# Counting edges by 512-column products, with the row gather let run freely

### What does this kernel compute?

```python
h = (x_flat @ W_gat).reshape(M, HEADS, NUM_EXPERTS)
e = leaky_relu(a_src[src] + a_dst[dst]); e_max = segment_max(e, dst)
ee = exp(e - e_max[dst]); denom = segment_sum(ee, dst)
agg = segment_sum(h[src] * (ee / (denom[dst] + 1e-16))[:, :, None], dst) + b_gat
scores = layernorm(agg).mean(over heads)          # M x 4
w = softmax(top2(scores))
for ei in range(4):
    g = where(topk_i == ei, w, 0).sum(-1)
    out += g * (gelu(x @ W1[ei] + b1[ei]) @ W2[ei] + b2[ei])
```

### What does the change do?

The one-hot of the low digit is stored so that four edges' low digits lie beside each other: one weight load takes 4 x 32 columns and one product multiplies it with the high digits of four edges, 512 columns. A quarter of the result is wanted (edge q with edge q); it is picked by a mask and a sum after the stage. The row gather no longer waits for blocks. The comparison of the list entries moves into the stage in four parts, VectorE copies the digits to PSUM, and the two products up of an expert are issued in pairs into other banks. The bias `b2`, split in three bf16 terms during attention, enters PSUM by one more product per step, and GpSimd's addition goes.

```diff
             def gather(first, last, done):
                 for l in range(first, last):
-                    if l % 2 == 0 and 2 <= l <= 2 * NBLK:
-                        pool.wait_ge(h_ready, l // 2)
                     pool.indirect_dma_start(gath[:, l, :], None, tab, ...).then_inc(done, 16)
...
-            pool.wait_ge(y_done, 8 * NCH)
-            for k in range(4):
-                r = slice(8 * k, 8 * k + 8)
-                pool.tensor_tensor(yb[:, r, :, :], yb[:, r, :, :], b2b[:]...broadcast_to([P, 8, EXP, C]),
-                                   ALU.add).then_inc(biased, 1)
...
-            def up(i, m):
+            def up(i, e):
...
+                for u in range(U):
+                    pe.matmul(ps[:, 4 * (e % 2) + u, :], w1[C * u:C * u + C, e, :], tns[C * u:C * u + C, :],
+                              start=True, stop=True).then_inc(f1_ready, 1)
...
             def down(i, m):
...
+                pe.matmul(ps[:, 2 + m % 2, 0:4 * C], b2_ones[0:96], b2_terms[0:96, e:e + 1, :].broadcast_to([96, 4, C]), start=True, stop=False)
                 for t in range(4):
                     mm = pe.matmul(ps[:, 2 + m % 2, t * C:(t + 1) * C], hid[:, m % 4, t * P:(t + 1) * P], w2[:, e, :],
-                                   start=True, stop=True)
+                                   start=False, stop=(t == 3))
...
             def count(blk, buf, first, last):
                 pe.wait_ge(h_ready, blk + 1)
-                for c in range(HC):
-                    r = slice(LB * (c % 4), LB * (c % 4) + LB)
-                    mm = pe.matmul(ps[r, 7, 0:HB], oh[:, buf, HB:HB + LB, c], oh[:, buf, 0:HB, c],
-                                   start=first and c < 4, stop=last and c >= HC - 4)
+                for c in range(0, HC, 4):
+                    mm = pe.matmul(ps[:, 7, :], ohl[:, buf, c // 4, :, :].rearrange("p m q -> p (m q)"), oh[:, buf, 0:HB, c:c + 4],
+                                   start=first and c == 0, stop=last and c == HC - 4)
                 mm.then_inc(h_used, 1)
...
                 if blk % 16 == 0:
+                    if blk:
+                        v.wait_ge(h_ready, blk)
+                    v.tensor_copy(pdig_w, hl2_w[:, :, blk * HC // 2:blk * HC // 2 + CH // 2]).then_inc(digits_staged, 1)
...
-                for s_, (first, n) in enumerate(((0, HB), (HB, LB))):
-                    ins = v.tensor_tensor(oh[:, buf, first:first + n, :], jp[:, 0:n, :],
-                                          pdig[blk // 16 % 2][:, s_, here]...broadcast_to([P, n, HC]), ALU.is_equal)
+                v.tensor_tensor(oh[:, buf, 0:HB, :], jp, pdig[:, 0, here]...broadcast_to([P, HB, HC]), ALU.is_equal)
+                v.tensor_tensor(ohl[:, buf], jp[:, 0:LB, 0:4]...broadcast_to([P, HC // 4, LB, 4]),
+                                pdig[:, 1, here]...broadcast_to([P, HC // 4, LB, 4]), ALU.is_equal)
...
             def chunk(i):
                 for m in range(16):
+                    if m == 6:
+                        list_one_hots(i)
+                    if m == 12 and i == 1:
+                        list_one_hots_by_bucket()
                     one_hot_block(i * 16 + m, m % 2)
...
             v.wait_ge(h_used, NBLK)
-            v.tensor_copy(cnt, ps[:, 7, 0:HB]).then_inc(cnt_done, 1)
-            one_hots()
+            g.link(v.tensor_tensor(cross, ps[:, 7, :]..., own_column...broadcast_to([P, HB, 4]), ALU.mult))
+            v.reduce_sum(cnt, cross, AX.X).then_inc(cnt_done, 1)
```

More of the change, by code:

```diff
@@ L209, in build @@
         oh = part2(0, (HB + LB) * HC, BF16).rearrange("p (n j c) -> p n j c", n=2, j=HB + LB)
+        ohl = oh[:, :, HB:HB + LB, :].rearrange("p n j c -> p n (j c)").rearrange("p n (k m q) -> p n k m q", m=LB, q=4)
         jp = part2(8192, 2048, BF16).rearrange("p (j c) -> p j c", j=HB)
@@ L212, in build @@
         cnt = part2(12416, HB)
-        pdig = [psum[:, 4 + n, :].bitcast(BF16).rearrange("p (s c) -> p s c", s=2) for n in range(2)]
-        pdig_w = [psum[:, 4 + n, :].rearrange("p (s c) -> p s c", s=2) for n in range(2)]
+        own_column, cross = part2(12544 + CH, 4), part2(0, CH).rearrange("p (j q) -> p j q", q=4)
+        pdig = psum[:, 6, :].bitcast(BF16).rearrange("p (s c) -> p s c", s=2)
+        pdig_w = psum[:, 6, :].rearrange("p (s c) -> p s c", s=2)
+        dlt = work[0:LT, 0, 0:2 * P]
+        b2_terms = b2b[:].rearrange("p e c -> p (e c)")[:, 0:P].bitcast(BF16).rearrange("p (e c) -> p e c", e=EXP)
+        b2_ones = b2b[:].rearrange("p e c -> p (e c)")[:, P:P + 64].bitcast(BF16)
         hl2_w = part2(14880, EC).rearrange("p (s c) -> p s c", s=2)
@@ L281, in build @@
         digits_staged = sem("digits_staged")
+        lists_copied, bias_chain, bias_ready = sem("list_columns_copied"), sem("bias_chain"), sem("bias_terms_ready")
         (seg_ready, ft_ready, ft_done, ex2_ready, lg_ready, lg_done, w_ready, sums_ready, mg_in, mg_out, gates_done,
@@ L292, in build @@
         last_row, edges_scaled, digits_shifted = sem("last_row_number_set"), sem("edge_ends_scaled"), sem("digits_shifted")
-        biased, lg_exp = sem("biased"), sem("weights_done")
+        lg_exp = sem("weights_done")
         rest_zeroed, rest_gathered, lists_gathered = (sem(n) for n in ("rest_zeroed", "rest_gathered", "lists_gathered"))
@@ L501, in _ @@
             pool.wait_ge(s_rows, 16 * 8)
-            pool.wait_ge(y_done, 8 * NCH)
-            for k in range(4):
-                r = slice(8 * k, 8 * k + 8)
-                pool.tensor_tensor(yb[:, r, :, :], yb[:, r, :, :], b2b[:].rearrange("p (t e) c -> p t e c", t=1).broadcast_to([P, 8, EXP, C]),
-                                   ALU.add).then_inc(biased, 1)
             with pool.If(overflow(pool) > 0):
@@ L726, in _ @@
             pe.wait_ge(fw_loaded, 16 * 9)
-            def up(i, m):
-                e, u, n = m // 2, m % 2, 8 * i + m
-                if m == 0:
+            def up(i, e):
+                n = 8 * i + 2 * e
+                if e == 0:
                     pe.wait_ge(tns_ready, i + 1)
-                    if isinstance(i, int) and i == 0:
+                    if i == 0:
                         pe.wait_ge(hb_done, 2)
[L734 to L737, removed]
+                        pe.wait_ge(bias_ready, 3)
+                if n >= 4:
+                    pe.wait_ge(hid_done, n - 2)
+                for u in range(U):
+                    pe.matmul(ps[:, 4 * (e % 2) + u, :], w1[C * u:C * u + C, e, :], tns[C * u:C * u + C, :],
+                              start=True, stop=True).then_inc(f1_ready, 1)
             def down(i, m):
@@ L761, in chunk @@
                 for m in range(8):
-                    if m < 7:
-                        up(i, m + 1)
+                    if m % 2 == 0 and m < 6:
+                        up(i, m // 2 + 1)
                     down(i, m)
@@ L963, in hidden @@
                     act.wait_ge(f2_ready, n - 3)
-                act.activation(hid[:, m % 4, :], ps[:, m % 2, :], ACT.Gelu, bias=b1c[:, m // 2:m // 2 + 1]).then_inc(hid_done, 1)
+                act.activation(hid[:, m % 4, :], ps[:, 4 * (m // 2 % 2) + m % 2, :], ACT.Gelu, bias=b1c[:, m // 2:m // 2 + 1]).then_inc(hid_done, 1)
             ybv = yb.rearrange("p (b u) e c -> p b u e c", u=U)
[L968 to L972, removed]
             def expert_out(i, m):
@@ L982, in experts @@
                         expert_out(i, m - 1)
-                    if m == 5 and 1 <= i < NCH - 1:
-                        stage_digits(i + 1)
                 expert_out(i, 7)
-            act.wait_ge(hl_loaded, 16)
-            for i in range(2):
-                stage_digits(i)
+            act.wait_ge(dl_turned, 1)
+            act.copy(endt[:].rearrange("p t b -> p (t b)"), ps[0:LT, 6, 2 * P:4 * P]).then_inc(lists_copied, 1)
+            act.copy(dlt, ps[0:LT, 6, 0:2 * P]).then_inc(lists_copied, 1)
             for i in range(NCH):
@@ L1024, in _ @@
             act.activation(sc, sc, ACT.Exp).then_inc(mg_out, 1)
-            act.wait_ge(biased, 4)
             act.wait_ge(gtok_ready, 2)
@@ L1249, in aside @@
                         fold_scores()
+                    elif n == 7:
+                        split_bias()
                     elif n == 8 * (B - 5) - 1:
@@ L1279, in finish_lists, with list_one_hots, list_one_hots_by_bucket, split_bias @@
                 v.wait_ge(idx_ready, 1)
[L1281 to L1287, removed]
+            def list_one_hots(k):
+                if k == 0:
+                    v.wait_ge(dl_stored, 16)
+                r = slice(64 * k, 64 * k + 64)
+                v.tensor_tensor(onehot[:, r, :], dlt[:, r].rearrange("p (b j) -> p b j", j=1).broadcast_to([LT, 64, PER]),
+                                jrow[0:LT, :].rearrange("p (b j) -> p b j", b=1).broadcast_to([LT, 64, PER]), ALU.is_equal).then_inc(oneh, 1)
+            def list_one_hots_by_bucket():
                 v.wait_ge(dlb_loaded, 64)
                 v.tensor_scalar(onehott, onehott, my_j, None, ALU.is_equal).then_inc(oneh, 1)
+            def split_bias():
```

(45 more changed lines are left out.)

### Where does the old version spend its time?

How to read it: one execution, slowest core, us unless ns; L and a number is a source line. 1 busy time by engine, 2 the same in 40 slices (tenths; PEclk the granted TensorE clock), 3 DMA queues, 4 the chain that set the end, 5 groups by cost and what they waited for, 6 DMA issues and landing times.

```text
span 958.2 us, 15611 instructions
## 1 busy us (share of the span) xinstructions
PE 636.6 (66%) x6112; PEld 339.0 (35%) x6112; DVE 751.5 (78%) x1483; ACT 315.6 (33%) x471; POOL 342.8 (36%) x388
## 2 busy tenths in 40 slices
PE   1504541589888888888888887989889895040531
PEld 1201120124334444434333454555555553030531
DVE  3799994888788888887887776878888885949666
ACT  2632251135455555554543542112121110100016
POOL 1000100018667777760000004555555556764000
PEclk8757785558799999998977976999999998565555
DMA  6000114000000000000000025000000001100001
GB/s 172 0 0 0 61 25 103 5 1 2 1 2 1 1 0 0 0 0 0 2 1 1 3 86 105 8 8 9 9 8 9 8 9 9 9 5 0 3 1 45
DMA packets 22003, 17.11 MB, mean 18 GB/s; under 512 B 13488, under 2 KB 18944, under 8 KB 21168
## 3 DMA queue, kind: packets, MB, share of 16 engines
q1 hardware_dynamic: 15424, 14.02, 5.3%
q0 software_dynamic: 5392, 2.18, 2.7%
q10 hardware_dynamic: 1120, 0.00, 0.1%
HBM read 10.51 MB, written 2.54 MB: 14 GB/s over the span
## 4 chain that ended last, share of the span: by engine, by line
PE 39%; DVE 37%; issue 7%; ACT 4%; another core or an unknown queue 2%; SPq 2%; DMA 0%; DVEq 0%; POOL 0%; ACTq 0%; POOLq 0%
PE psum L754 11%; DVE mx L1295 10%; PE psum L608 8%; DVE arena L1373 5%; PE psum L663 3%; PE psum L624 3%; PE psum L745 2%; PE psum L736 2%; SPq L396 2%; DVE arena L1058 2%; PE psum L639 2%; DVE arena L1054 2%; ACT arena L1030 2%; DVE arena L1477 2%
## 5 line engine op out<-in xcount | busy, mean ns | idle before, releaser
L1373 DVE TENSOR_TENSOR arena<-arena,psum 128x4096 bf16<-128x4096 bf16 (+1 forms) x128 | 181.8, 1482 | 41.1 <-PE psum L754 19.9
L1295 DVE TENSOR_REDUCE mx<-psum 128x2 f32<-128x512 f32 x256 | 164.3, 683 | 59.7 <-PE psum L624 58.5
L488 POOL DMA_INDIRECT work<-node_rows,idx x160 | 154.3, 965 | 114.8 <-DVE arena L1373 61.8
L930 ACT ACTIVATE arena<-psum 128x1024 f32<-128x1024 f32 x128 | 130.9, 1023 | 112.6 <-PE psum L639 112.6
L608 PE MATMUL psum<-arena 128*32 128x256 f32 x1024 | 149.9, 418 | 1.0 <-ACT arena L938 0.5
L754 PE MATMUL psum<-arena 128*32 128x128 bf16 x2048 | 137.3, 421 | 19.1 <-issue 15.0
L463 POOL TENSOR_SCALAR work<-arena,cF 128x184 f32<-128x184 f32 x128 | 93.3, 741 | 110.6 <-DVE gone L1244 57.1
L624 PE MATMUL psum<-arena 32*128 32x256 bf16 x512 | 82.6, 301 | 31.9 <-DVE mx L1295 20.0
L754 PEld LDWEIGHTS psum<-arena 128*32 128x32 bf16 x2048 | 77.7, 150 | 65.8 <-issue 31.7
L608 PEld LDWEIGHTS psum<-arena 128*32 128x32 f32 x1024 | 51.6, 116 | 62.3 <-issue 34.4
L964 ACT ACTIVATE arena<-psum,b1c 128x512 f32<-128x512 f32 x32 | 21.5, 686 | 153.4 <-PE psum L736 153.4
(11 more groups left out here) (290 smaller groups left out, 900.0 us busy)
## 6 DMA issues: line engine op xcount, KB each, us to landing
work<-work SPq DMA_DIRECT2D x48, 64.0 KB, 2.0
work<-node_rows,idx POOLq DMA_INDIRECT x160
arena<-in_L_ffn_edge_index_dram SPq DMA_DIRECT2D x2, 1024.0 KB, 12.4
work<-edge_nodes SPq DMA_DIRECT2D x4, 368.0 KB
digits<-arena SPq DMA_DIRECT2D x1, 1024.0 KB, 3.9
arena<-digits SPq DMA_DIRECT2D x1, 1024.0 KB, 6.1
arena<-in_jpat_dram SPq DMA_DIRECT2D x1, 1024.0 KB, 7.8
out_dram<-work SPq DMA_DIRECT2D x4, 256.0 KB, 2.3
```

The lines of the kernel that those rows point to most:

```text
L488: pool.indirect_dma_start(gath[:, l, :], None, tab, bass.IndirectOffsetOnAxis(ap=idx[:, l:l + 1], axis=0)).then_inc(done, 16)
L930: act.activation(pbuf[:, n % 4, :, :, :], ps[:, 2 + 2 * (n % 2):4 + 2 * (n % 2), :].rearrange("p j (k q) -> p j k q", k=U), ACT.Exp).then_ ...
L1295: v.reduce_max(mx[:, h, :], ps[:, h % 2, :].rearrange("p (u k) -> p u k", u=U), AX.X).then_inc(mx_done, 1)
L1373: ins = v.tensor_tensor(oh[:, buf, first:first + n, :], jp[:, 0:n, :], pdig[blk // 16 % 2][:, s_, here].rearrange("p (j c) -> p j c", j=1) ...
```

### How fast was the old version?

| what | value |
|---|---|
| median of three runs | 959.46 us (958.8 to 961.76) |
| the profiled execution's own time | 959.73 us |
| its span | 958.2 us, mean granted TensorE clock 0.809 |
| busy in the span | TensorE 636.6 us, VectorE 751.5 us, ScalarE 315.6 us, GpSimd 342.8 us |
| first one-hot of the stage starts, last product of it ends | 579.0 us, 804.1 us |
| counts copied from PSUM by VectorE | at 811.59 us |
| gather (160 indirect DMAs) starts, last one ends | 580.4 us, 844.9 us |
| products of line 796 (192) start, end | 838.5 us, 852.0 us; 1.9 and 2.6 us gaps between single ones until 847.9 us |
| bias added by GpSimd | 852.2 to 872.8 us |

### What did the forecast say?

TensorE was taken to bound the stage before the change, VectorE after it. Gains of 23 + 5 + 7 + 12.7 + 4, less 4, make about 48 us, hence 912 us, between 896 and 934 us.

### Did it help?

Slower: a run takes 14.5% more time than it did.

The changed kernel takes 1099.96 us (1095.06 to 1101.3) against 960.12 us measured beside it, a ratio of 1.1445 with a 95% interval of 1.1423 to 1.1467: 14% slower. The forecast was 912 us.

What follows compares the result with a forecast made beforehand.

Steps and rivals of the forecast that it cites:

- The step that failed: Row gather in the stage: without its waits, 1.25 us per row, it ends near 780 us instead of 844.9 us.
- TensorE's step gets shorter and VectorE becomes the bound: In the stage: TensorE's step falls from 6.74 to 5.5 to 6 us, VectorE sets about 202 us against 225, gaining 23 us.
- The later start: Start of the stage: the first one-hot begins later, which together with splitting the bias costs about 4 us.
- The pause before the counts: Pause before the counts are taken: it may shrink, gaining 4 us.
- From the counts to the 192 products: Behind the stage: the 8.7 us list comparison goes, ScalarE's copy and exponentials then set the pace, gaining 5 us.
- The 192 products behind the stage: Products of line 796: gaps among them were taken as the gather's doing, and their going counted as 7 us gained.
- The backward scans: Four scans, slow ones beside GpSimd's bias addition: without it their 14.5 us shrink by 12.7 us.
- products which read four edges at a stride run at half the column rate: Stage rival: 3.4 us or more per block, step 9.1, stage 290, kernel about 990 us; slower in all 0.04.
- the small comparison loses its speed: Milder rival: the small comparison in runs of four costs 35 us more, ending near 945 us; slower in all 0.04.

### Why was the prediction wrong?

**The main cause.** Without its waits the gather issues an indirect DMA every 1.26 us for 200 us, and from some 30 us after its start until it ends TensorE's completions come out one per 1.40 us, whatever the instruction. A block of eight weight loads and eight products then takes 22.4 us instead of 1.9 us, and VectorE and ScalarE wait for it. The stage, forecast at 202 us, took 390.4 us (588.48 to 978.85 us). Three measurements show it. With only the waits put back into the changed kernel it took 948.38 us instead of 1099.96 us. With only the waits deleted from the kernel before it took 1119.54 us instead of 961.21 us. With the indirect DMAs replaced by as steady a stream of GpSimd's writes it took 908.01 us.

**The step that failed** is the one on the gather: "The gather, free at 1.25 us each, ends near 780 us instead of 844.9 us", booked as a pure gain. The end was right within 9 us (789.0 us). That the gather would leave the other engines alone was assumed and not looked at, and the profile before had the sign: behind the stage the gather was already without waits, and there single products of TensorE stood with gaps of 1.9 and 2.6 us before them until just behind its end. VectorE's copy of the counts, too, came 7.5 us after the last product's record (811.59 us against 804.06 us). The prediction read the gaps between the products as the gather's doing, counted their going as a gain of 7 us, and didn't ask what the same freedom would do to the stage with its thousands of instructions. With its waits the kernel before kept the indirect DMAs of the stage 1.74 us apart in the mean.

The loss rises steeply as the indirect DMAs move closer, which is how one so large came from so small a difference of distance. With the waits put back into the changed kernel the mean distance was 1.56 us and VectorE was idle 3.9 us before its large one-hots. With a pause of GpSimd's own before every fourth row it was 1.42 us and 102.8 us (the kernel took 1016.66 us), with the pause before every sixteenth row 1.30 us and 194.6 us (1097.75 us).

**The rest of the sum held in the main**, as the changed kernel shows when GpSimd writes zeros instead of issuing the indirect DMAs (908.0 us; the forecast was 912 us, and the kernel before takes 960 us). The figures below are of that run unless another is named:

- TensorE's step gets shorter and VectorE becomes the bound: right. The eight 512-column products of a block are recorded within 1.90 us, the estimate being 1.75 us; VectorE is busy 48.6 of 50 us. First one-hot to last product took 198.8 us (589.0 to 787.8 us) against the forecast of 202 us and 225 us before.
- The later start was booked with 4 us together with the split of the bias. The first one-hot came 10 us later than before (589.0 against 579.0 us), so this term was too small by at least 6 us.
- The pause before the counts was to shrink by 4 us and shrank by 7.5 us: the counts are taken 0.04 us after the last product.
- From the counts to the 192 products, 26.9 us before, took 19.6 us: 7.2 us gained, 5 us forecast; ScalarE's copy and exponentials do set this stretch, as VectorE waits 2.81 us for them.
- The 192 products behind the stage (from 838.5 us in the kernel before) took 5.15 us instead of 13.5 us, 8.4 us gained, 7 us forecast.
- The backward scans took 1.84 us instead of 14.53 us, 12.7 us gained as forecast. The Trainium skill says of a VectorE instruction with two SBUF inputs that it contends with a GpSimd instruction that reads SBUF (page "SBUF — State Buffer", section "Who interferes with whom"). The trace agrees: three of the four scans took 4.74 us each beside GpSimd's addition of the bias, and without it each took about 0.5 us.

The measured terms add up to 52 us gained against 48 us forecast. That the total came so close is in part luck, as the later start was missed in one direction and the other terms in the other.

**The rivals named for slower were the wrong ones.** The first was that products which read four edges at a stride run at half the column rate, the second that the small comparison loses its speed. Products that read four edges at a stride were not slowed (eight in 1.90 us, 0.24 us each, where the rival had 3.4 us or more), and the small comparison in runs of four keeps its speed (0.68 us in both kernels). The time given for the first of the two does not add up either: with a stage of 290 us for 202 us, 912 us becomes 1000 us and not 990 us. The prediction gave slower 0.04, from a list of things the change adds. What it took away, a wait, was on no such list.

**What stays open.** Which part of an indirect DMA is in TensorE's way, what GpSimd does to issue it, its many small packets or its semaphore updates, was not separated. The amount of data is unlikely to be it, as the DMA engines were busy to 12% and moved 10 GB/s. Code that comes late is unlikely too: the two queues that load instructions moved 2 packets, 0.02 MB, between 604 and 788 us in the changed kernel, and in the kernel before with only its waits deleted the records of single instructions come evenly 1.40 us apart. Every timed execution of the changed kernel lists a span and a granted clock, so its instructions were being recorded; whether the recording has a part in the 1.40 us is not shown. Why the loss rises so steeply between 1.56 and 1.42 us is open as well, and so is whether the mean distance is the right measure, as the pattern of the pauses changed with it.

### What carries over to other kernels?

Before a wait is removed from a GpSimd queue of indirect DMAs, look for a place in the trace where that queue already runs back to back and see what TensorE does there; single products some 2 us apart with "issue" before them are the sign. If the gather isn't needed soon, pace it: a write of 0.6 us by GpSimd, waited for, before every second indirect DMA turned 1099.96 us into 937.12 us, and needs no tie to other engines. Pace it to its end, as the last 32 rows, left without a pause there, still held the 192 products behind the stage to 34.6 us instead of 5.15 us. A merged product (512 columns instead of four of 128) is worth more in such a stretch, as the price there is per instruction: beside the free gather 9 blocks of one-hots were begun with merged products and 4 without.

### What did the runs show of the hardware?

- With indirect DMAs 1.25 to 1.26 us apart, TensorE's completions came every 1.40 us for each instruction, with bf16 products of 512 or 128 columns and with fp32 products alike; a weight load cost as much as a product (records of load, product and load 1.40 us apart with the 128-column products). The records of other products, eight in 3.60 us, run ahead of that, so that the wait shows up at VectorE and ScalarE as one for "another core or an unknown queue".
- In the patterns tried the large loss sets in between mean distances of 1.56 and 1.42 us. The Trainium skill states that "PE and ACT never wait on anyone" and that a DMA never contends with a compute engine (page "SBUF — State Buffer", section "Who interferes with whom"). These are statements on SBUF's ports; for TensorE as a whole the measurement decides otherwise, with 1.40 us an instruction beside the gather and 0.12 us (16 instructions in 1.90 us) without it.
- The clock followed: in the stretch from 604 to 788 us, TensorE with little to do, the granted clock was 0.55 of full speed, near its lower level of 1.2 GHz, against 0.99 from 600 to 788 us in the kernel before, near 2.4 GHz. This didn't cause the stall: even at the lower level eight products are recorded in 3.60 us (1.90 us at the higher one), and not in 22.4 us. With GpSimd busy but no indirect DMAs the clock was 0.93.
